# The order of the weight loads and sums beside the self-attention of a decoder layer

## What was changed

The store of the split weights is issued after the load of task 4 (the second context chunk), and the load of W2 after that of task 7 (the fifth chunk) and once the store has landed. VectorE sums W2 with batch 6 and W1 with batch 7. `SUMS` names the batch and the index of the weight, 0 for W1 and 1 for W2.

```diff
-        SUMS = {6: 0, 7: 1}
+        SUMS = {6: 1, 7: 0}
...
                 for i, task in enumerate(tasks):
                     if i >= 2:
                         sp.wait_ge(s_staged, i - 1)
                     for dst, src in task:
                         sp.dma_start(dst(stage[i % 2]), src).then_inc(s_stage[i % 2], 16)
...
-                sp.wait_ge(s_staged, 3)
-                sp.dma_start(w_dram[2:NH].rearrange("h p n -> p h n"),
-                             wall[:, 2:NH, :, :].rearrange("p h c d -> p h (c d)")).then_inc(s_wsave, 16)
+                    if i == 4:
+
+                        sp.dma_start(w_dram[2:NH].rearrange("h p n -> p h n"),
+                                     wall[:, 2:NH, :, :].rearrange("p h c d -> p h (c d)")).then_inc(s_wsave, 16)
+                    if i == 7:
+                        sp.wait_ge(s_wsave, 16)
+                        sp.dma_start(w2_32[:, :].rearrange("p (k n) -> p k n", k=FF // P),
+                                     W2T.rearrange("(k p) n -> p k n", p=P)).then_inc(s_w2, 16)
                 sp.wait_ge(s_staged, len(tasks) - 1)
                 sp.dma_start(stage[1][:, :, :].rearrange("p k n -> p (k n)").rearrange("p (h n) -> p h n", h=NH),
                              Wout.rearrange("(h d) n -> d h n", d=DH)).then_inc(s_wout, 16)
                 sp.wait_ge(s_staged, len(tasks))
                 sp.dma_start(stage[0][:, :, :], W1T.rearrange("(k p) n -> p k n", p=P)).then_inc(s_w1, 16)
-                sp.wait_ge(s_wsave, 16)
-                sp.dma_start(w2_32[:, :].rearrange("p (k n) -> p k n", k=FF // P),
-                             W2T.rearrange("(k p) n -> p k n", p=P)).then_inc(s_w2, 16)
```

## What the kernel has to compute

```python
# x: 16 x 112 x 256, ctx_768: 16 x 375 x 192
x = layernorm(x + self_attention(x))             # 16 heads of 16, 4 key groups, within each batch
x = layernorm(x + cross_attention(x, ctx_768))   # 8 heads of 128; all 6000 context rows for all 1792 tokens
x = layernorm(x + ffn(x))

def _ternary(w):
    scale = jnp.maximum(jnp.mean(jnp.abs(w)), 1e-08)
    w_t = jnp.clip(jnp.round(w / scale), -1.0, 1.0)
    return w + jax.lax.stop_gradient(w_t - w)

def ffn(x):
    h = gelu(x @ _ternary(W1).T + b1)            # W1: 1024 x 256
    return h @ _ternary(W2).T + b2               # W2: 256 x 1024
```

## The kernel as it stood

| | before |
|---|---|
| median of 3 runs | 2295.71 us (2293.75 to 2295.78) |
| the profiled execution | 2295.08 us |
| its span | 2293.0 us |
| granted TensorE clock, mean | 0.997 |
| busy: PE / DVE / ACT / POOL | 98% / 85% / 81% / 83% of the span |
| the chain that ended last, by engine | PE 80%, POOL 9%, DVE 5%, DMA 3%, issue 2%, ACT 2% |

### One profiled run, no edit

One profiled execution on the slowest core, in us unless ns is written; L12 is line 12 of the kernel. 1 busy time (PEld: TensorE's weight loads), 2 busy tenths in 40 slices (PEclk: granted clock), 3 DMA queues, 4 the chain that ended last, 5 costly groups with the idle time before them and its releaser, 6 DMA issues.

```text
span 2293.0 us, 61827 instructions
## 1 busy us (share of the span) xinstructions
PE 2239.1 (98%) x25966; PEld 1972.4 (86%) x25966; DVE 1957.0 (85%) x2167; ACT 1867.1 (81%) x2231; POOL 1897.3 (83%) x1157
## 2 busy tenths in 40 slices
PE   8898999999999999999999999999999999999898
PEld 4467998899889998899888998999889988989886
DVE  6878888888888888888888888888888888888877
ACT  5357888888888888888888888888888888888855
POOL 8775888888888888888878898888878888899953
PEclk9999999999999999999999999999999999999999
DMA  7410000000000000000000000000000000001220
GB/s 200 160 51 7 9 9 16 9 11 8 16 8 9 11 8 16 9 9 11 15 9 9 8 12 13 11 9 9 15 9 11 6 11 9 9 20 41 96 79 33
DMA packets 65300, 57.77 MB, mean 25 GB/s; under 512 B 32768, under 2 KB 57856, under 8 KB 65024
## 3 DMA queue, kind: packets, MB, share of 16 engines
q1 hardware_dynamic: 65024, 53.81, 8.4%
HBM read 30.99 MB, written 15.47 MB: 20 GB/s over the span
## 4 chain that ended last, share of the span: by engine, by line
PE 80%; POOL 9%; DVE 5%; DMA 3%; issue 2%; ACT 2%; SPq 0%; POOLq 0%; DVEq 0%; ACTq 0%
PE psum L441 32%; PE psum L473 11%; PE psum L466 11%; PE psum L471 6%; PE psum L469 6%; POOL e_lo L1690 5%; PE psum L606 4%; PE psum L596 4%; DVE run_max L1135 2%; DMA fold_t<-fold 2%; PE psum L736 2%; PE psum L613 1%; POOL e_hi L1684 1%; ACT ring L890 1%; PE psum L784 1%
## 5 line engine op out<-in xcount | busy, mean ns | idle before, releaser
L1690 POOL TENSOR_TENSOR e_lo<-ring,e_hi 128x1024 f16<-128x1024 f32 (+1 forms) x665 | 1387.5, 2102 | 196.0 <-ACT ring L905 161.3
L1135 DVE TENSOR_TENSOR run_max<-psum,run_max 128x1024 f16<-128x1024 f32 (+1 forms) x616 | 738.7, 1199 | 179.6 <-ACT ring L890 175.6
L890 ACT ACTIVATE ring<-psum 128x1024 f32<-128x1024 f32 (+1 forms) x672 | 673.7, 1003 | 168.8 <-PE psum L441 94.2
L1156 DVE SCALAR_TENSOR_TENSOR ring<-ring,psum 128x1024 f32<-128x1024 f32 (+1 forms) x672 | 793.6, 1188 | 0.4 <-PE psum L702 0.4
L441 PE MATMUL psum<-qx_hi,k_hi 128*128 128x256 f16 x2632 | 718.1, 273 | 7.1 <-DVE run_max L1135 7.1
L441 PE MATMUL psum<-qx_lo,k_hi 128*128 128x256 f16 x2632 | 718.0, 273 | 0.0
L441 PE MATMUL psum<-qx_hi,k_lo 128*128 128x256 f16 x2632 | 718.0, 273 | 0.0
L473 PE MATMUL psum<-v_main,e_lo 128*128 128x129 f16 x4032 | 710.8, 219 | 0.0
L905 ACT ACTIVATE ring<-ring 128x1024 f32<-128x1024 f32 (+1 forms) x672 | 696.2, 1037 | 0.6
L466 PE MATMUL psum<-v_main,e_hi 128*128 128x257 f16 x2016 | 550.0, 273 | 2.8 <-POOL e_lo L1690 2.8
L471 PE MATMUL psum<-v_main,e_hi 128*128 128x128 f16 x2016 | 446.7, 222 | 0.0
(11 more groups left out here) (205 smaller groups left out, 3062.2 us busy)
## 6 DMA issues: line engine op xcount, KB each, us to landing
o_scratch<-o_buf SPq DMA_DIRECT2D x56, 128.0 KB, 1.9
raw<-o_scratch SPq DMA_DIRECT2D x14, 512.0 KB, 4.6
stage<-in_ctxT SPq DMA_DIRECT2D x6, 500.0 KB, 3.9
stage<-in_ctxT SPq DMA_DIRECT2D x12, 250.0 KB, 4.9
w_scratch<-wall SPq DMA_DIRECT2D x1, 2304.0 KB, 11.0
wall<-w_scratch SPq DMA_DIRECT2D x6, 384.0 KB, 3.3
x<-in_xT SPq DMA_DIRECT2D x4, 448.0 KB, 6.4
res<-in_x SPq DMA_DIRECT2D x1, 1792.0 KB, 16.2
```

Source lines behind the costliest of these rows:

```text
L890: a.activation(ring[:, f % SLOTS, 0:n], pair(f)[:, 0:n], ACT.Copy).then_inc(s_kept, 1)
L1135: ins = v.tensor_tensor(run_max[:, 0:n], pair(f)[:, 0:n], run_max[:, 0:n], ALU.max)
L1156: v.scalar_tensor_tensor(slot, slot, LIFT, psum[:, 6, 0:QB].unsqueeze(1).broadcast_to([P, t, QB]), ALU.add, ALU.subtract).then_inc(s_sub, 1)
L1690: g.tensor_tensor(e_lo[f % NEL][:, 0:n], slot, e_hi[f % NEH][:, 0:n], ALU.subtract).then_inc(s_lo, 1)
```

## Measured

New time over old: 0.9974, so close to no change.

| | before | changed |
|---|---|---|
| median of 8 runs | 2295.74 us (2293.43 to 2297.86) | 2289.76 us (2287.66 to 2291.50) |
| ratio, 95% interval | | 0.9974 [0.9965, 0.9983] |
| the profiled execution, its span | 2295.08 us, 2293.0 us | 2291.41 us, 2289.3 us |

The account below looks back on a forecast made before the run. The prediction took VectorE, with TensorE, to set self-attention's pace at 6.3 us per batch. It summed 4.36 us of wait and 0.5 us of clock to 4.8 us: 2295.7 - 4.8 = 2290.9 us, range 2289.0 to 2293.2.

Parts of the forecast that it names:

- The wait of 4.36 us goes: VectorE at batch 6 of self-attention: its 4.36 us wait for W1 vanishes, as W2 is summed there at 81.5 us.
- 0 to 0.9 us from the clock, say 0.5: TensorE's clock stays up after batch 6, sparing VectorE's 0.90 us wait for the slowed key product; taken as 0.5 us.
- W1 will be there with 4.5 us to spare; GpSimd slips by 1 to 4 us inside that: VectorE asks for W1 at about 90.4 us, landed at 85.9; GpSimd's staging slips 1 to 4 us behind the store.
- The thresholds and GpSimd's ternary weights move forward; after the sums the chain runs through PE and DVE, so the saving passes undiminished: After the sums, thresholds and ternary weights move forward with VectorE; the whole saving, 4.8 us, reaches the kernel's end.
- The way to the other side: Rival: store and W2 delay context loads, staging ends 10 us or more later, larger batch 7 wait; 2297 us, slower 0.04.

## Looking back

### Why the prediction was right, and what its sum got wrong

The kernel was forecast at 2290.9 us, 4.8 us less, and measured 2289.76, 6.0 us less (ratio 0.9974, interval 0.9965 to 0.9983). **The main cause**: VectorE, which sets the pace during self-attention, no longer stands 4.36 us at batch 6, ahead of the sum of a weight's absolute values, for a weight (W1) whose load had to wait for the end of GpSimd's staging; and TensorE, which idled 5.17 us behind it and was then granted half its clock, keeps the full clock. The stretch from batch 6 to the start of the cross-attention shrank from 79.02 to 73.35 us: 4.46 us of wait and 1.21 us of clock.

- *The wait of 4.36 us goes.* Right. Measured 4.46. Four other orders bear it out: with the new order alone the wait was 6.64 us and the kernel slower by 0.13%, with the new transfers alone 5.24 us and slower by 0.12%; with both sums in batch 7 it was gone with the old transfers and 0.17 us with the new, and the stretch was 75.75 and 75.90 us. So the transfers' place has no worth of its own. It only lets W2, which landed at about 72.6 us, and not W1, be the weight that is there at 81.5 us.
- *0 to 0.9 us from the clock, say 0.5.* This is the term that was mis-sized: it is 1.21 us. The trace of the kernel before showed a 0.90 us wait ahead of the key's low part, and I halved it. The residual add, which takes the next TensorE result of that batch, came later too (0.81 us after the key's low part instead of 0.59). The whole batch is the measure: 8.85 us before, 7.64 after. With TensorE kept at work through the wait, on matmuls that nobody reads, and 4.02 us of the wait left in place, the batch took 7.64 us as well, which shows the clock as the cause; the kernel's time (ratio 0.9993, interval 0.9983 to 1.0002) is too coarse to show it. The granted clock was 0.50 after the idle time, which is 1.2 of 2.4 GHz, and the same two matmuls took 0.93 us instead of 0.55. (The two terms as the forecast had them, 4.36 and 0.5, also add up to 4.86 and not to 4.8.) The Trainium skill, page "TensorE: Matmul & The Clock Gate", section "Part 1: The HAM clock gate (the "warmup" mystery)", says that the gate has these two levels and goes by how busy the array has been. The traces agree: 0.50 after 5.17 us idle, 1.00 with TensorE kept at work.
- *W1 will be there with 4.5 us to spare; GpSimd slips by 1 to 4 us inside that.* Right, and closer than it reads. GpSimd waited 1.79 us for the third context chunk, whose load now followed the store, and 0.88 and 0.46 us for two later ones, loaded about W2 (0.17 us each before); W1's load went out 2.3 us later and landed at about 88.3 us, and VectorE, faster than forecast, asked at 89.5. 1.2 us were left. That W2's load might hold chunks up too was not in the prediction's expected course, only in its rival.
- *The thresholds and GpSimd's ternary weights move forward; after the sums the chain runs through PE and DVE, so the saving passes undiminished.* The result held (5.67 us at batch 8 and at the cross-attention), the reason was incomplete. GpSimd is just as tight: from the thresholds on it works without a gap for some 50 us, and a transpose of TensorE waits for one of its last tiles by 0.57 us before the change and 0.56 us after it. It passed because GpSimd's start moved too, from 100.83 to 95.57 us. With each sum a batch later, no wait at batch 6 and the thresholds at 102 us, the gain was there at batch 10 (5.04 us) and gone by batch 15: the kernel came out at a ratio of 1.0007 (interval 0.9997 to 1.0016), with TensorE waiting 3.83 and 2.54 us for tiles of GpSimd.
- *The way to the other side*, that staging would end 10 us or more late, did not happen: it ended 2.3 us late.

Left open: the last transposition of `fold` landed after 4.0 us in the changed kernel's profiled execution and 2.5 in that of before. It took 4.0 too with the new order of sums alone, and with both sums in batch 7 and the transfers as before, so the move is not needed for it. Over the eight profiled kernels it took 2.5 us in two and 4.0 to 4.7 in six; what decides between them stays open. The 4.46 and 1.21 us are also read from one profiled execution of each kernel. How the 1.21 us varies between executions was not measured, but the mean clock of all eight of the changed kernel lay at 0.998 to 1.000, and that of the kernel before at 0.995 to 0.999.

### What to carry to other kernels

When a paced engine waits for a load that hangs on a buffer coming free, ask which other load of the same kind could be there by then, and give it that slot; here it took the reordering of loads and of uses together, and either alone cost time. Before moving work later to escape a wait, follow what hangs on it to the end: a second engine with no slack took back the whole gain here, from 30 us further on. Price a wait of TensorE's supplier by the whole next round of the loop at either clock, not by the one wait that the clock shows in it.

### What the runs showed of the hardware

- Idle time of TensorE cost more than the wait itself: after 5.17 us idle the following batch was 1.21 us longer, at a granted clock of 0.50 in its first 4 us. After a wait of 3.06 us, behind two sums in a row, TensorE went back to work at 93.25 us and the clock was at 0.50 from 96 to 98 us. With the same order of sums and the store and W2's load early, it waited 3.33 us and had the low clock from about 93 us.
- One 1 MB load took 8.8 us (Wout, issued 5 us behind a store of 2304 KB) and 5.3 us with the store out of the way. Yet the 2.3 us that GpSimd waited for it were worth nothing, as GpSimd then stood 9.8 us for the thresholds.
